# Loading the tile numbers ten at a time instead of four, on four engines

### What does this kernel compute?

```python
logits = jnp.einsum('th,eh->te', x, router_w)
topk_logits, topk_idx = jax.lax.top_k(logits, K)          # K = 2 of E = 8
probs = jax.nn.softmax(topk_logits, axis=-1)
hmid = gelu(jnp.einsum('th,efh->etf', x, w1) + b1[:, None, :])   # H = 128, F = 256
y = jnp.einsum('etf,ehf->eth', hmid, w2) + b2[:, None, :]
out = jnp.einsum('eth,te->th', y, combine)
...
x = x + _L0_ffn_ref(_layernorm(x, axis=-1), ...)
```

### What does the change do?

One constant. It sets how many numbers one register load fetches and how many registers a set has; the helpers that use it are the same on the four engines, here VectorE's:

```diff
-GROUP = 4
+GROUP = 10
 
             def experts_of(s):
                 if s == EARLY:
                     v.wait_ge(s_table, 2)
                 if s % GROUP == 0:
                     n = min(GROUP, TILES - s)
                     v.load(packed_v[s // GROUP % 2][0:n], table[32:33, s:s + n])
                 return both_experts(v.snap(packed_v[s // GROUP % 2][s % GROUP]))
```

### What did one profiled run look like?

How to read it: one execution, slowest core, us unless ns; L and a number is a source line. 1 busy time by engine, 2 the same in 40 slices (tenths; PEclk the granted TensorE clock), 3 DMA queues, 4 the chain that set the end, 5 groups by cost and what they waited for, 6 DMA issues and landing times.

```text
span 472.6 us, 11387 instructions
## 1 busy us (share of the span) xinstructions
PE 382.2 (81%) x2812; PEld 341.3 (72%) x2812; DVE 356.8 (76%) x1329; ACT 321.6 (68%) x773; POOL 268.7 (57%) x331
## 2 busy tenths in 40 slices
PE   1264179979888889897978698949999999999990
PEld 1222158778767768685857597949999999999990
DVE  7999999977999999995451659645777777677770
ACT  5782388878878879776443844735777777777750
POOL 6970746453888787575452237773544555555541
PEclk9995579989999999999988889997999999999996
DMA  8659000000020202020214123433333333333200
GB/s 258 185 154 315 11 2 0 1 1 2 12 84 1 96 1 96 2 94 26 73 41 132 35 67 124 137 100 101 107 98 96 102 105 111 99 108 110 77 4 0
DMA packets 33283, 37.42 MB, mean 79 GB/s; under 512 B 5254, under 2 KB 29331, under 8 KB 33092
## 3 DMA queue, kind: packets, MB, share of 16 engines
q1 hardware_dynamic: 27236, 23.56, 17.3%
q0 software_dynamic: 5984, 13.13, 8.0%
HBM read 19.52 MB, written 18.92 MB: 81 GB/s over the span
## 4 chain that ended last, share of the span: by engine, by line
PE 46%; DVE 25%; issue 7%; ACT 6%; POOL 5%; DMA 1%; DVEq 0%; POOLq 0%; ACTq 0%; SPq 0%
PE up_p L985 14%; PE down_p L1002 7%; PE up_p L1002 7%; PE down_p L829 5%; DVE stats L1088 4%; PE turn_p L801 4%; ACT rows L658 3%; DVE work L1152 2%; ACT work L631 2%; DVE work L1150 2%; PE route_p L867 2%; PE down_p L994 2%; DVE mom L1094 2%; POOL sorted_rows L560 1%; POOL scale L542 1%
## 5 line engine op out<-in xcount | busy, mean ns | idle before, releaser
L588 POOL DMA_INDIRECT out<-result,out_id x91 | 89.4, 983 | 84.4 <-DVE result L1466 58.5
L985 PE MATMUL up_p<-xt,work 128*128 128x128 f32 x728 | 99.3, 281 | 1.0 <-ACT work L775 0.8
L560 POOL DMA_INDIRECT sorted_rows<-rows,pos x64 | 77.1, 1205 | 39.9 <-DVE pos L1207 22.6
L985 PEld LDWEIGHTS up_p<-xt,work 128*128 128x128 f32 x728 | 91.0, 196 | 1.7 <-issue 1.0
L760 ACT ACTIVATE hid_t<-up_p 128x512 f32<-128x512 f32 x91 | 54.3, 596 | 52.5 <-PE up_p L985 52.0
L775 ACT ACTIVATE work<-mw_c 128x256 f32 x182 | 65.7, 414 | 1.4 <-issue 1.4
L829 PEld LDWEIGHTS down_p<-w_sb,work 128*128 128x128 f32 x512 | 60.7, 192 | 5.1 <-issue 4.8
L829 PE MATMUL down_p<-w_sb,work 128*128 128x128 f32 x512 | 63.5, 277 | 0.0
L801 PE MATMUL turn_p<-ident,work 128*128 128x128 f32 x192 | 28.2, 295 | 30.4 <-ACT work L644 12.2
L618 ACT ACTIVATE work<-up_p,b_all 128x512 f32<-128x512 f32 x64 | 41.3, 681 | 16.9 <-PE up_p L815 16.8
L1002 PE MATMUL down_p<-mw_sb,hid_t 128*128 x368 | 50.2, 281 | 0.6 <-ACT hid_t L760 0.6
(11 more groups left out here) (237 smaller groups left out, 771.1 us busy)
## 6 DMA issues: line engine op xcount, KB each, us to landing
tin<-sorted_rows SPq DMA_DIRECT2D x91, 136.0 KB, 2.1
resid<-in_x SPq DMA_DIRECT2D x8, 512.0 KB, 3.7
sorted_rows<-zeros SPq DMA_DIRECT2D x29, 136.0 KB, 2.3
out<-result,out_id POOLq DMA_INDIRECT x91
work<-in_mw SPq DMA_DIRECT2D x1, 1024.0 KB, 6.6
sorted_rows<-rows,pos POOLq DMA_INDIRECT x64, 2.5
work<-in_w SPq DMA_DIRECT2D x1, 256.0 KB
w_sb<-in_w SPq DMA_DIRECT2D x1, 256.0 KB
```

The source lines that it names most:

```text
L560: g.indirect_dma_start(sorted_dram, bass.IndirectOffsetOnAxis(pos[b % 2][:, j:j + 1], 0), rows[b % ROWBUFS][:, j, :], None).then_inc(s_sor ...
L588: g.indirect_dma_start(out_rows, bass.IndirectOffsetOnAxis(out_id[k][:, :], 0), result[k][:, :], None, bounds_check=TOKENS - 1, oob_is_err ...
L985: last = t.matmul(mid_p[s % 2][:, c * TILE:(c + 1) * TILE], ring[s % RING][:, c * 128:(c + 1) * 128], xt[s % 2][:, :], start=True, stop=True)
```

### What were the times without the change?

| what | value |
|---|---|
| median of three runs | 474.57 us (473.45 to 475.64) |
| profiled execution, its own time | 474.35 us |
| span of the profile | 472.6 us |
| TensorE matmuls busy | 382.2 us, 81% |
| VectorE busy | 356.8 us, 76% |
| ScalarE busy | 321.6 us, 68% |
| GpSimd busy | 268.7 us, 57% |
| chain that ended last, largest shares | PE 46%, DVE 25%, issue 7% |

### What was predicted before the run?

TensorE's matmuls were taken to bound the tile stretch, with loads paid out of slack. The terms -0.4 + 0.35 + 0.3 = +0.25 us, near zero, gave 474.5 us, range 473.0 to 476.0.

### Did it help?

Change in run time: +3.6%.

The changed kernel takes 491.46 us (median of 9 runs, 490.58 to 492.66) beside 474.55 us for the kernel before (10 runs). The ratio is 1.0359, 95% interval 1.0339 to 1.0379. The forecast of 474.5 us, in a range of 473.0 to 476.0, missed by 17 us.

What follows compares the result with a forecast made beforehand.

Steps and rivals of the forecast that it cites:

- TensorE sets the pace at 1.90 us a tile: Stretch where tiles are worked off: back-to-back matmuls on TensorE fill the 1.90 us from one up-projection to the next.
- the old loads hide in slack: On VectorE, a load's 0.37 us fits into 0.51 us of idling; 13 fewer loads empty about 4.8 us, shorten nothing.
- The gain of 0.4 us around 287 us: Where the chain runs on VectorE, 286.98 to 287.43 us: the fifth tile's load goes, about -0.4 us.
- the price of a new load: Loads may grow with ten numbers, at three places on the chain, by perhaps 0.1 us each: +0.3 us in the sum.
- The strongest way to be slower: Loads of 0.86 us overrun slack on VectorE and TensorE's feeder, stalling TensorE at ten groups: about 477.5 us; slower: chance 0.07.
- only the feeding engines' loads can stall TensorE: Steady stretch: feeding engines run ahead, no load between tiles on the chain; a stall was priced only through VectorE and feeder.
- The first twenty tiles: Crowded start of the kernel: reshuffling can go either way by a microsecond, left outside the sum.
- The end: Tile 90 gets its own VectorE load behind the first expert's sum of tile 89; little slack remains, about +0.35 us.

### Why was the prediction wrong?

**The main cause.** A register load of ten numbers takes three to seven times as long as one of four, which no longer fits into the slack between two tiles. The loads' times fit a count of reads, one after the other, of which the group of ten needs many. On TensorE's queue one number took 0.30 us, four from a start at a multiple of four 0.33 us, four from another start 1.02 us, three 0.81 us, ten 1.1 us from a right start and 2.4 us from a wrong one, twenty from a right start 1.38 us. That is 0.30 us for the first read and about 0.25 us for each further one, with four numbers in a read only where the start is a multiple of four and four are left (for ten from a wrong start this gives 2.55 us, a little over what was measured). The reads are inferred from these times, not seen, and the only wrong start tried was two numbers off. Groups of four always start right and are one read. Groups of ten start right at every second group, and then make four reads (4 + 4 + 1 + 1); at the others they make ten. With the ten kept and only the starts put right the kernel took 481.15 us instead of 491.46; with the four kept and only the starts put wrong it took 486.45 us instead of 474.93. By the Trainium skill, "Runtime: NRT & Kernel Launch" (Instruction fetch mechanics), a register load costs about 200 ns a register, even in bulk; here, from a table in SBUF, each further number read by itself took about 250 ns, which is near it, but four numbers from a right start took 0.33 us together, and the measurement decides. By the Trainium skill, "DMA: Bandwidth & Descriptors" (Latency and other measured facts), a tensor load has a floor of about 600 ns; here one took 0.33 us, and the measurement decides.

**Step by step.**

- TensorE sets the pace at 1.90 us a tile, and the old loads hide in slack: right. VectorE idled 0.51 us a tile and lost 0.37 us to a load, so removing loads could gain nothing in the steady stretch, where TensorE was busy for all of the 125 us from 330 to 455 us.
- The gain of 0.4 us around 287 us was a wrong reading. The prediction put a load of VectorE's into the gap from 286.98 to 287.43 us, but its loads around there start at 279.2 and 292.9 us (source-line view of the kernel before), and the chain fills the gap with short pieces of other work, none of them a register load:

```profile
L1431 DVEq TENSOR_LOAD <-table x1: 349/349/349, 279.2 to 279.2; - x1
...
L1431 DVEq TENSOR_LOAD <-table x1: 545/545/545, 292.9 to 292.9; - x1
```

- The step that failed is the price of a new load. The prediction took the 0.34 us of a load of four and added "perhaps 0.1 us" for ten numbers. It grew by 0.8 us at every second group and by about 2 us at the others. The clue stood in the rows: the loads' maximum was 750 ns on VectorE, which is the last load, of three numbers. Fewer numbers, twice the time: that said that four is a special case, and it was passed over.
- The strongest way to be slower was named with the right mechanism (longer loads outrun the slack on VectorE and on the engine that feeds TensorE, and TensorE stalls at each group) but priced at 0.86 us a load and 477.5 us. With 2.4 us instead, a slow group cost TensorE 3.4 us and a less slow one 0.8 to 1.0 us.
- That only the feeding engines' loads can stall TensorE was too narrow. TensorE's own queue makes the same load and issues nothing meanwhile. With the change on TensorE alone the kernel took 482.25 us, and a 2.43 us load left 1.74 us without a matmul; with the change on the other three alone it took 481.86 us, with 0.5 to 0.7 us lost behind ScalarE's load and 0.8 to 1.1 us ahead of a down-projection soon after it at each slow group of the steady stretch, and nothing at the shorter ones.
- The first twenty tiles were forecast to shift by a microsecond either way. The fetch of tile 20 landed 4.2 us later: 3.65 us because the last scatter of sorted rows started later, 0.7 us because SyncE's load on the chain took 1.02 us instead of 0.30.
- The end was about right in size, 0.4 us more behind the last up-projection beside a forecast of 0.35 us. The single number of tile 90 took 0.31 us on VectorE. That the load of three numbers at tile 88 (0.75 us) goes away was left out of the sum.

**What stays open.** The two halves of the change cost 7.3 and 6.9 us alone and 16.9 together, 2.7 us more than their sum. In the one profile of each, that excess lies before tile 20: its fetch lands 4.2 us later with the whole change, 0.9 us later with TensorE's part alone and 0.6 us earlier with the other three. From there to the last up-projection the halves lose 9.5 and 7.4 us and the whole 14.3, less than their sum. TensorE's clock is no explanation of the excess in the steady stretch, since it fell once in the profile of the whole change (granted 0.58 for 3.9 us after a gap of 2.20 us, about 1.6 us lost) and once in that of TensorE's part alone (0.60 for 3.6 us after 1.84 us).

Why the last scatter of sorted rows starts 3.65 us later (313.39 to 317.04 us) is not shown. TensorE, ScalarE and VectorE each spend 1.2 to 1.3 us on their first load, but with every group of ten at a right start they do so too, and there the last scatter starts at 313.36 us, as in the kernel before. What differs early in the profile of the whole change is TensorE's granted clock: 0.60 from 262 to 270 us, beside 0.79 in the kernel before and 0.79 to 0.84 in the three profiles with ten numbers a load on right starts, on TensorE alone and on the other three. How much of the delay that carries, and what brought it about, was not isolated.

### What carries over to other kernels?

When numbers go from a table to registers, count reads, not instructions: load four that start at a multiple of four (a padded table if need be), and expect some 0.25 us for each further read, as on all four engines here. An amortised cost is worth amortising only where it is on the path; here 23 loads of 0.33 us left TensorE busy throughout the steady stretch, and 5 of 1.38 us made the kernel 6 us slower, because what must fit into the slack is one load and not their sum. And when one of 23 like instructions takes twice as long as the others, find out why before scaling any of them.

### What did the runs show that was not expected?

A register load of three numbers takes longer (0.81 us on TensorE's queue) than one of four (0.33 us), and one of ten can take longer (2.4 us) than one of twenty (1.38 us). Engines loading at the same time showed no sign of slowing each other down: TensorE's load at tile 30 took 2431 ns with its loads alone enlarged, and 2409 ns with all four engines' enlarged, while VectorE's overlapped it. A wait in the profile can bear the name of an engine when it was the waiting engine's own queue that was late, as the 0.57 us put down to ScalarE while its loads were short.
